# Edge-convolution network: pair rows copied and chosen one group ahead, a fourth gather buffer, and later look-up one-hots on ScalarE

### Which function is being tuned?

```python
def _edge_conv(x, src, dst, w1, bb1, w2, bb2):
    xi = x[dst]
    xj = x[src]
    m = jnp.concatenate([xi, xj - xi], axis=-1)
    h = jax.nn.relu(m @ w1 + bb1) @ w2 + bb2
    agg = jax.ops.segment_sum(h, dst, num_segments=N)
    cnt = jax.ops.segment_sum(jnp.ones((dst.shape[0],), h.dtype), dst, num_segments=N)
    return agg / jnp.maximum(cnt, 1.0)[:, None]
...
for l in range(3):
    x = _edge_conv(x, src, dst, W1[l], b1[l], W2[l], b2[l])
    if l < 2:
        x = jax.nn.relu(x)
return x
...
x = _layernorm(x + _L0_gnn_ref(x, edge_index, ...), axis=-1)
```

### Which lines change?

- The source jobs get a fourth buffer (`JOB_SLOTS = 4`) up to and into the first two rounds of layer 0 (a round is eight groups); later rounds use three. 60 jobs instead of 63 are done ahead of the pairs, 24 of them from the node table. The first two rounds of layer 0 have four jobs, the others three.
- In layer 0 ScalarE copies the pairs of group n + 1 right behind the copy of `feat` of group n, and not behind the ReLUs of n; VectorE chooses those of n + 1 in the stage of n, ahead of its scan, and not at the start of the stage of n + 1.
- For the look-ups of groups 12 to 35 the one-hots are made by ScalarE, in two passes for each half (Square of the difference, then Relu of 1 minus that), in one loop with the loads and stores of `ahead`. VectorE keeps those of groups 0 to 11 and all selections.

```diff
-JOB_SLOTS = 3
+JOB_SLOTS = 4
+LATE_SLOTS = 3
 ROUND = 2 * SLOTS
 EARLY = 36
-BEFORE = 63
+BEFORE = 60
+FULLER = 2
...
+        def late_job(i, j):
+
+            more = i if isinstance(i, int) and i < FULLER else FULLER
+            return BEFORE + i * LATE_SLOTS + more + j
+
+        def late_places(i):
+
+            return (0, 3, 6, 5) if isinstance(i, int) and i < FULLER else (0, 3, 6)
...
-            over_groups(sp, load_round, size=ROUND, peel=2)
+            over_groups(sp, load_round, size=ROUND, first=FULLER, peel=2)
...
                 if not isinstance(n, int) or n < NG // ROUND * ROUND:
-                    for j, at in enumerate((0, 3, 6)):
+                    for j, at in enumerate(late_places(i)):
                         if k == at:
-                            gather_job(jobs * JOB_SLOTS + j, jobs, j)
+                            gather_job(late_job(i, j), jobs, j)
...
-                pe.wait_ge(hot_made, 2 * (g + 1))
+                if isinstance(g, int) and g < LOOK_FIRST:
+                    pe.wait_ge(hot_made, 2 * (g + 1))
+                else:
+                    pe.wait_ge(later_hot_made, 2 * (g - LOOK_FIRST + 1))
...
-            over_groups(act, turn_ahead, count=NEXT_CHUNKS, peel=1)
+            def later_hot(i, k):
+                g = i * SLOTS + k
+                act.wait_ge(hi_spread, g + 1)
+                wait_alone(act, row_found, (g - 1) * T)
+                for a in range(2):
+                    act.activation(look_hot[k % 2][:, a, :], hi_ps[k % 2], ACT.Square, bias=less_parts[:, a:a + 1]).then_inc(hot_squared, 1)
+                for a in range(2):
+                    act.wait_ge(hot_squared, 2 * (g - LOOK_FIRST) + a + 1)
+                    act.activation(look_hot[k % 2][:, a, :], look_hot[k % 2][:, a, :], ACT.Relu, bias=one[:, :], scale=-1.0)\
+                        .then_inc(later_hot_made, 1)
+
+            def hot_and_turn(i, k):
+                later_hot(i + LOOK_FIRST // SLOTS, k)
+                turn_ahead(i, k)
+
+            over_groups(act, hot_and_turn, count=EARLY - LOOK_FIRST, peel=0)
+            for c in range(EARLY - LOOK_FIRST, NEXT_CHUNKS):
+                turn_ahead(c // SLOTS, c % SLOTS)
...
                         act.activation(feat[k % 2][by_copy, 0:span(l, n)], feat_ps[k % 2][by_copy, 0:span(l, n)], ACT.Copy)\
                             .then_inc(feat_copied, 1)
+                    if l == 0 and exists(n + 1):
+                        s_next, use = (k + 1) % SLOTS, i + (k + 1) // SLOTS
+                        act.wait_ge(paired[s_next], 16 * (T // 2) * (use + 1))
+                        act.activation(near_half(0, s_next), paired_rows[s_next][:, :, :], ACT.Copy).then_inc(copied, 1)
...
                                            bias=b1_sb[:, l * HH + h:l * HH + h + 1]).then_inc(hidden_kept, 1)
-                    if l == 0 and exists(n + 1):
-                        s_next, use = (k + 1) % SLOTS, i + (k + 1) // SLOTS
-                        act.wait_ge(paired[s_next], 16 * (T // 2) * (use + 1))
-                        act.activation(near_half(0, s_next), paired_rows[s_next][:, :, :], ACT.Copy).then_inc(copied, 1)
...
             def look_and_ring(i, k):
                 make_ahead((i - LOOK_FIRST // SLOTS) * SLOTS + k, i - LOOK_FIRST // SLOTS, k)
-                look(i, k)
+                select(i * SLOTS + k - 1)
...
+            def choose(n, k):
+
+                wait_alone(dve, copied, n + 1)
+                if not isinstance(n, int) or n >= 2:
+                    wait_alone(dve, feat_copied, n - 1)
+                dve.tensor_copy(same_ps[k % 2], same_prev[:, bass.ds(n * T + 1, T // 2, 2)]).then_inc(same_shown, 1)
+                wait_alone(dve, same_shown, n + 1)
+                dve.copy_predicated(near_half(0, k)[:, 1:T:2, :],
+                                    same_ps[k % 2].unsqueeze(2).broadcast_to([P, T // 2, D]),
+                                    paired_rows[k][:, 0:T:2, :]).then_inc(chosen, 1)
+
+            choose(0, 0)
...
                     n = i * SLOTS + k
-                    if l == 0 and exists(n):
-
-                        wait_alone(dve, copied, n + 1)
-                        wait_alone(dve, feat_copied, n - 1)
-                        dve.tensor_copy(same_ps[k % 2], same_prev[:, bass.ds(n * T + 1, T // 2, 2)]).then_inc(same_shown, 1)
-                        wait_alone(dve, same_shown, n + 1)
-                        dve.copy_predicated(near_half(0, k)[:, 1:T:2, :],
-                                            same_ps[k % 2].unsqueeze(2).broadcast_to([P, T // 2, D]),
-                                            paired_rows[k][:, 0:T:2, :]).then_inc(chosen, 1)
...
                             .then_inc(rows_made, 1)
+                    if l == 0 and exists(n + 1):
+                        choose(n + 1, (k + 1) % SLOTS)
                     m = n - 1
```

More of the change, by code:

```diff
@@ L132, in program @@
         two_parts = sb("two_parts", [P, 2])
+        less_parts = sb("less_parts", [P, 2])
+        one = sb("one", [P, 1])
         line_at = sb("line_at", [P, 1])
@@ L286, in program @@
         hot_made = sem("hot_made")
+        hot_squared = sem("hot_squared")
+        later_hot_made = sem("later_hot_made")
         row_found = sem("row_found")
@@ L470, in _, with finish_job @@
             sp.wait_ge(job_cleared, JOB_SLOTS)
-            def finish_job(m, i, j):
+            def finish_job(m, i, j, slots=JOB_SLOTS):
                 if isinstance(m, int) and m >= NG:
@@ L475, in finish_job @@
                 wait_alone(sp, job_gathered[j], 16 * T * (i + 1))
-                if not isinstance(m, int) or m + JOB_SLOTS < NG:
-                    sp.dma_start(job_idx[j][:, :], src_i[:, cols(m + JOB_SLOTS)]).then_inc(job_idx_loaded[j], 16)
+                if (not isinstance(m, int) or m + slots < NG) and (j < LATE_SLOTS or not isinstance(m, int) or m < late_job(FULLER - 1, 0)):
+                    sp.dma_start(job_idx[j][:, :], src_i[:, cols(m + slots)]).then_inc(job_idx_loaded[j], 16)
                 sp.dma_start(by_group(xj_rows)[bass.ds(m, 1), :, :].rearrange("a p n -> p (a n)"),
@@ L489, in _ @@
             for j in range(JOB_SLOTS):
-                sp.wait_ge(job_stored[j], 16 * -(-(SLOTS - j) // JOB_SLOTS))
+                sp.wait_ge(job_stored[j], 16)
             for k in range(SLOTS):
@@ L500, in load_round @@
                 if k == 0 and (not isinstance(n, int) or n < NG // ROUND * ROUND):
-                    for j in range(JOB_SLOTS):
+                    for j in range(LATE_SLOTS):
                         wait_alone(sp, job_stored[j], 16 * jobs)
-                if isinstance(n, int) and n >= NG // ROUND * ROUND:
-                    sp.wait_ge(job_stored[k], 16 * jobs)
+                if isinstance(n, int) and n >= late_job(NG // ROUND - 1, 0):
+                    sp.wait_ge(job_stored[n - late_job(NG // ROUND - 1, 0)], 16 * (BEFORE // JOB_SLOTS + NG // ROUND))
                 if not isinstance(n, int) or n >= SLOTS:
@@ L509, in load_round @@
                 if not isinstance(n, int) or n < NG // ROUND * ROUND:
-                    for j, at in enumerate((2, 5, 7)):
-                        if k == at:
-                            finish_job(jobs * JOB_SLOTS + j, jobs, j)
-            over_groups(sp, load_round, size=ROUND, peel=2)
+                    for j in range(len(late_places(i))):
+                        if k == (2, 5, 7, 7)[j]:
+                            finish_job(late_job(i, j), jobs, j, LATE_SLOTS if len(late_places(i)) == LATE_SLOTS else JOB_SLOTS)
+                    if isinstance(i, int) and i == FULLER - 1 and k == ROUND - 1:
+                        sp.wait_ge(job_stored[LATE_SLOTS], 16 * (jobs + 1))
+            over_groups(sp, load_round, size=ROUND, first=FULLER, peel=2)
             for l in range(1, L):
@@ L589, in _ @@
             pool.memset(eps[:, :], EPS)
+            pool.memset(one[:, :], 1.0)
+            pool.iota(less_parts[:, :], [[-1, 2]], base=0, channel_multiplier=-2, allow_small_or_imprecise_dtypes=True)
             pool.memset(zeros16[:, :], 0.0)
@@ L690, in _ @@
                 pool.wait_ge(ahead_stored[j], 16 * sum(1 for c in range(NEXT_CHUNKS) if c % SLOTS == j))
-            over_groups(pool, gather_round, size=ROUND, peel=2)
+            over_groups(pool, gather_round, size=ROUND, first=FULLER, peel=2)
             for l in range(1, L):
@@ L763, in look @@
                     spread(g + 2, k % 2)
-            over_groups(pe, look, count=EARLY, peel=1)
+            over_groups(pe, look, count=EARLY, first=LOOK_FIRST // SLOTS, peel=1)
             pe.wait_ge(looked, EARLY * T)
@@ L1237, in look @@
                 g = i * SLOTS + k
-                dve.wait_ge(hi_spread, g + 1)
                 if not isinstance(g, int) or g >= 2:
                     wait_alone(dve, row_found, (g - 1) * T)
+                dve.wait_ge(hi_spread, g + 1)
                 for a in range(2):
```

### What does the profiler show before the change?

One profiled execution on the slowest core, in us unless ns is written; L12 is line 12 of the kernel. 1 busy time (PEld: TensorE's weight loads), 2 busy tenths in 40 slices (PEclk: granted clock), 3 DMA queues, 4 the chain that ended last, 5 costly groups with the idle time before them and its releaser, 6 DMA issues.

```text
span 2317.7 us, 41428 instructions
## 1 busy us (share of the span) xinstructions
PE 1516.1 (65%) x7205; PEld 798.0 (34%) x7205; DVE 1419.1 (61%) x3859; ACT 1280.2 (55%) x2852; POOL 1499.8 (65%) x1592
## 2 busy tenths in 40 slices
PE   6844534767666667676888888868888888830000
PEld 2223422333333333333444444434444444420000
DVE  6986971333343333345777777756666666668877
ACT  6940002444444444444555555546666666668888
POOL 7666777444444544416777777757777777757776
PEclk9977766899999999998999999989999999975555
DMA  8767993333333433324444444435555555545555
GB/s 150 170 168 228 261 249 71 79 85 82 82 84 84 82 83 82 84 55 71 79 80 79 81 79 79 80 65 93 106 106 104 107 106 104 104 107 156 157 152 141
DMA packets 524950, 255.96 MB, mean 110 GB/s; under 512 B 371164, under 2 KB 492769, under 8 KB 524919
## 3 DMA queue, kind: packets, MB, share of 16 engines
q0 software_dynamic: 50400, 64.88, 18.0%
q10 hardware_dynamic: 213078, 111.72, 18.0%
q1 hardware_dynamic: 261440, 79.04, 15.0%
HBM read 150.88 MB, written 103.66 MB: 110 GB/s over the span
## 4 chain that ended last, share of the span: by engine, by line
POOL 27%; PE 23%; issue 20%; DMA 19%; DVE 5%; ACT 2%; ACTq 2%; DVEq 1%; SPq 1%; POOLq 0%
POOL rows L607 21%; PE hidden_ps L852 9%; DMA rows<-edge_rows,idx 8%; PE value_ps L819 6%; PE feat_ps L791 4%; DMA xj_rows<-job_rows 3%; DMA idx<-start_of 3%; DMA job_rows<-x_in,job_idx 3%; POOL job_rows L625 2%; PE back_ps L833 2%; POOL rows L666 2%; POOL job_rows L617 2%; DMA job_rows<-node_table,job_idx 2%; ACT rows L997 1%; PE mask_ps L805 1%
## 5 line engine op out<-in xcount | busy, mean ns | idle before, releaser
L607 POOL DMA_INDIRECT rows<-edge_rows,idx x784 | 741.2, 945 | 285.5 <-issue 227.3
L852 PE MATMUL hidden_ps<-arena,w_sb 128*128 128x512 f32 x1176 | 592.2, 627 | 14.6 <-DVE arena L1298 7.7
L975 ACT ACTIVATE arena<-value_ps,b_sb 64x256 f32<-64x256 f32 x588 | 276.3, 470 | 332.4 <-PE value_ps L819 319.5
L791 PE MATMUL feat_ps<-ident,rows 128*128 128x128 f32 x1176 | 206.6, 302 | 377.3 <-DVE rows L1280 236.9
L992 ACT ACTIVATE arena<-hidden_ps,b_sb 128x512 f32<-128x512 f32 x588 | 395.0, 686 | 59.7 <-PE hidden_ps L852 48.5
L638 POOL DMA_INDIRECT paired_rows<-next_rows,pair_idx x196 | 184.9, 944 | 294.9 <-DMA pair_idx<-dst_word 251.8
L966 ACT ACTIVATE arena<-feat_ps 64x512 f32<-64x512 f32 (+1 forms) x294 | 174.2, 592 | 352.8 <-PE feat_ps L791 327.1
L791 PEld LDWEIGHTS feat_ps<-ident,rows 128*128 128x128 f32 x1176 | 135.2, 149 | 613.5 <-issue 263.5
L819 PE MATMUL value_ps<-arena,w_sb 128*64 128x256 f32 (+1 forms) x2352 | 344.8, 417 | 1.1 <-ACT arena L992 1.1
L1332 DVE TENSOR_TENSOR_SCAN arena<-mask_ps,arena 65x512 f32<-65x512 f32 x196 | 250.0, 1275 | 130.7 <-ACT arena L975 127.6
L852 PEld LDWEIGHTS hidden_ps<-arena,w_sb 128*128 128x128 f32 x1176 | 202.7, 192 | 282.3 <-issue 277.3
(11 more groups left out here) (163 smaller groups left out, 1641.8 us busy)
## 6 DMA issues: line engine op xcount, KB each, us to landing
edge_rows<-made_all ACTq DMA_DIRECT2D x294, 128.0 KB
rows<-edge_rows SPq DMA_DIRECT2D x196, 128.0 KB
rows<-edge_rows,idx POOLq DMA_INDIRECT x980
xj_rows<-job_rows SPq DMA_DIRECT2D x98, 130.0 KB
node_table<-arena ACTq DMA_DIRECT2D x7, 1820.0 KB
rows<-xj_rows SPq DMA_DIRECT2D x98, 130.0 KB, 2.7
edge_rows<-made_all ACTq DMA_DIRECT2D x98, 130.0 KB
arena<-x_in ACTq DMA_DIRECT2D x7, 1792.0 KB, 12.5
```

What stands on the lines that cost most here:

```text
L607: pool.indirect_dma_start(out=places[:, t, :], out_offset=None, in_=table, in_offset=bass.IndirectOffsetOnAxis(ap=idx[k][:, t:t + 1], axis ...
L791: last = pe.transpose(feat_ps[k % 2][:, t:G:T], rows[k][:, t, 1:1 + 2 * D], ident[:, :])
L852: pe.matmul(hidden_ps[:, h, 0:span(l, n)], w1_sb[:, l, h * P:(h + 1) * P], feat[b][:, 0:span(l, n)], start=True, stop=True).then_inc(hidde ...
L975: last = act.activation(value[b][0:D, e * G // 2:e * G // 2 + c], value_ps[e * D:(e + 1) * D, 0:c], ACT.Identity, bias=b2_sb[e * D:(e + 1) ...
```

### How long did it take before?

| | us |
|---|---|
| median of 3 runs | 2311.13 (2310.89 to 2314.18) |
| the profiled execution: time | 2319.47 |
| the profiled execution: span of the records | 2317.7 |
| busy: PE, POOL, DVE, ACT | 1516.1, 1499.8, 1419.1, 1280.2 |
| granted TensorE clock, mean | 0.876 |
| last look-up selected / first pair gather / first turn of layer 0 begins, at | 331.3 / 366.8 / 372.3 |

### Faster or slower?

Change in run time: -11.0%.

| | before | after |
|---|---|---|
| median, us | 2311.77 (2310.89 to 2314.18, 4 runs) | 2058.16 (2056.05 to 2060.15, 4 runs) |
| ratio | | 0.8901, 95% interval 0.8886 to 0.8917 |
| span of the profiled execution, us | 2317.7 | 2056.9 |
| first gather from the node table starts, us | 223.0 | 208.8 |
| first pair gather starts, us | 366.8 | 333.6 |

The kernel is 11% faster. Of the 260.8 us that the span lost, 228.7 lie in layer 0 and 33.2 ahead of it; the rest of the kernel gives back 1.1.

The account below looks back on a forecast made before the run. The prediction took TensorE's 4.69 us a group as layer 0's floor, above GpSimd's 4.4, and assumed 5.2. Gains of 156 in layer 0 and 15 ahead of it, less 5 for look-ups, made 166 us: 2148 us, range 2105 to 2220.

Parts of the forecast that it names:

- The cause: Layer 0: TensorE waits 2.1 us a group in a program-order loop; copying and choosing one group ahead should close this wait.
- The time of a group after the change: Layer 0: a group was to take 5.2 us in place of 6.79.
- the term of 156 us: Layer 0's gain: 98 groups times the fall from 6.79 to 5.2 us a group.
- The 4.69: Layer 0: TensorE's busy time in us a group before the change, taken as the floor.
- The friction: Layer 0: two nearly full engines were to cost some 0.3 us a group, read from layer 1's 5.3 us.
- The 5.2: Layer 0: the us a group taken for the changed kernel, from TensorE's 4.69 floor and some 0.3 of friction.
- What limits now: Layer 0 after the change: GpSimd's gathers at 4.4 us a group come next, with TensorE's 4.69 as the floor.
- The stretch ahead of layer 0: Before layer 0: GpSimd makes 24 instead of 27 jobs, 15 us less; the look-ups may give 5 us back.
- The one-hots: Look-ups ahead of layer 0: moving work from VectorE to ScalarE brings little and may give 5 us back.
- The way to slower that was named: Layer 0: ScalarE stands at the copy for late pairs, 6.9 us a group; look-ups cost 15 more; about 2325 us, slower 0.04.
- The sum itself: Whole kernel: 156 + 15 - 5 = 166 us less, given as 2148 us.

### Why was the prediction wrong: the direction and the cause held, two sizes did not?

The forecast was 2148 us (2105 to 2220); 2058.16 us was measured.

**The cause, right.** The prediction said that TensorE waited in a loop of program order (ReLUs, copy of the pairs, choice, turn) and that copying and choosing one group ahead closes it. This is the main cause of the outcome. TensorE's wait for the choice fell from 194.1 us (between 400 and 1030 us) to 9.2 (between 370 and 770), and layer 0 from 665.6 to 436.9 us. With copy and choice put back alone, and all else of the change kept, layer 0 took 659.2 us and the kernel 2279 us, so they are worth 221 us of the 254. The loop in the kernel before (start us, duration us, what, idle before):

```profile
601.74 0.66 PE L791 MATMUL feat_ps<-ident,rows 128*128 128x128 f32 x4 [2.09 <-DVE rows L1280]
...
603.98 1.98 PE L852 MATMUL hidden_ps<-arena,w_sb 128*128 128x512 f32 x4
...
606.00 0.69 ACT L992 ACTIVATE arena<-hidden_ps,b_sb 128x512 f32<-128x512 f32 x1 [0.17 <-PE hidden_ps L852]
...
606.58 0.41 ACT L997 ACTIVATE rows<-paired_rows 128x256 f32<-128x256 f32 x1
607.37 0.16 DVE L1278 COPY feat_ps<-same_prev 128x2 int32 x1 [0.90 <-ACT rows L997]
...
607.69 0.31 DVE L1280 COPY_PREDICATED rows<-feat_ps,paired_rows 128x128 f32<-128x128 int32 x1 [0.15 <-DVE feat_ps L1278]
...
608.05 0.66 PE L791 MATMUL feat_ps<-ident,rows 128*128 128x128 f32 x4 [2.10 <-DVE rows L1280]
...
614.38 1.07 PE L791 MATMUL feat_ps<-ident,rows 128*128 128x128 f32 x4 [2.10 <-DVE rows L1280]
...
622.27 0.65 PE L791 MATMUL feat_ps<-ident,rows 128*128 128x128 f32 x4 [2.24 <-DVE rows L1280]
```

The hidden product ends at 605.96 us, the last ReLU, the copy and the choice follow one after the other, and the next turn waits for them.

**Both moves are needed, and the scan decides how they go together.** With the copy ahead and the choice at its old place a group took 5.35 us, since the choice stood behind the scan of the group before, and the kernel 2138 us. With the choice ahead and the copy at its old place VectorE stood 2.99 us at the choice with the scan behind it, and the kernel took 2403 us, slower than before the change.

**The time of a group after the change, the step that failed.** The prediction took 5.2 us: TensorE's 4.69 of busy time as the floor, and some friction on top. It was 4.40 in the middle of the layer, 0.8 us less, and over the layer the term of 156 us measured 228.7. Three mistakes lie in it.
- The 4.69 was the mean at a granted clock of 0.92, with groups of both levels in it. At the full level a group is 4.25 us of work: with two of the four gathers left out of every job in layer 0 TensorE was busy 99.8% of the time, at 4.25 us a group. Before the change, in the rows above, the two groups from 601.74 to 608.05 and from 608.05 to 614.38 us began at the full level and took 6.3 us each; the group from 614.38 to 622.27 began with its turn at the half level (1.07 us in place of 0.66) and took 7.9. Such a group came about once in three, so that the mean was 6.79. About 0.5 us a group was the half clock (1.2 in place of 2.4 GHz), and it went with the waits: with copy and choice at their old places the granted clock was 0.91 again. The closed loop gave 6.31 - 4.27 = 2.0 us and the clock 0.5; GpSimd's pace took back 0.1.
- The friction was read from layer 1 (5.3 us a group with four gathers, that is 5.0 of GpSimd), and put on top of TensorE's floor instead of GpSimd's. In layer 0 it did not appear at all: 201 gathers in 250 us are one every 1.244 us, the spacing of back-to-back gathers, with TensorE at 97%.
- The 5.2 is more than the two terms give: 4.69 and 0.3 of friction are 5.0. The other 0.2, which is 20 us over 98 groups, has no row. Only the first 16 groups, with four jobs a round, ran near it: 5.25 us a group from 340 to 420 us (320 matmuls).

**What limits now, half right.** The prediction named GpSimd's 4.4 us as a bound and took TensorE's as the higher one. It is GpSimd, with its 3.5 gathers of 1.244 us a group: with two gathers left out of each job in layer 0, 28 us went (2030 us), and TensorE became the limit at 4.25 us a group.

The Trainium skill, "DMA: Bandwidth & Descriptors", section "Issuing engine by pattern", gives indirect transfers to GpSimd. The trace agrees: all its gathers are issued there, and SyncE and ScalarE issue only plain transfers. By that rule the gathers stay on GpSimd; no run tried another engine.

**The stretch ahead of layer 0, mis-sized.** The prediction had 10 us (15 for three jobs less, 5 lost to the one-hots of ScalarE); it was 33.2. Most of the missing part is the fourth buffer, a term that the prediction left out. Before, GpSimd waited 28.2 us in the gathers of the sources for the stores of earlier jobs, which the prediction did not read:

```profile
POOL job_rows L625 <- DMA xj_rows<-job_rows: 28.2, 13, 4.4
```

With four buffers these waits are 1.2 us:

```profile
POOL job_rows L644 <- DMA xj_rows<-job_rows: 1.2, 4, 0.3
```

Only 14.2 us of them arrived, because GpSimd then stood at the stores of the node table: the one wait of 11.5 us in front of its first gather from that table, at 208.8 us. The timeline does not name what ended it; the view of the stores of the table (L958) does:

```profile
208.79 0.94 POOL L636 DMA_INDIRECT job_rows<-node_table,job_idx  x1 [11.55 <-issue]
...
L958 ACTq DMA_DIRECT2D node_table<-arena x7: 1522/5405/6434, 158.5 to 184.9; - x7
...
who waited for it (us, times):
  POOL job_rows L636: 11.5, 1
```

The other 19.0 us lie between that gather and the first pair gather: 12 gathers less, 15 us, and some 4 us of the same kind of waits. Most of the 15 us are no gain of the kernel, since the same gathers are made within layer 0. With three buffers and 63 jobs ahead, altered together, layer 0 began 27.8 us later and was 11.4 us shorter, and the time was 16.5 us longer in all: of these some 13 fall to the fourth buffer (27.8 less the 15 of the gathers), which no run altered by itself.

**The one-hots, nearly right.** "Bring little" held: with them back on VectorE the kernel took 2055.56 us, the same. The 5 us that they should have cost did not come: the last chunk of `ahead` was done at about 317 us with ScalarE's one-hots and at about 324 with VectorE's, and in both kernels GpSimd made its first pair gather at 333.6.

**The way to slower that was named** (ScalarE standing at the copy for pairs that land late) did not come as a wait in each group: between 370 and 770 us it was 20.8 us in 18 places.

The sum itself is off by little: 2311 less 166 us is 2145 and not 2148.

### What carries over to other kernels?

When engines in program order wait for each other once a group, draw the loop and see that every part of it moves: the copy moved ahead alone gave two thirds of the gain here (2138 us from 2279), the choice moved ahead alone made the kernel slower (2403). For the floor that is left, take the work of a group from a stretch at the full clock, and compare it with each other engine's count times its back-to-back spacing; the larger one is the forecast, and friction goes on top only where a row shows it. Work moved from one stretch into another that the same engine paces gains little: the 12 gathers that left the preparation, 15 us, cost 11 in layer 0.

### What did the runs show of the hardware?

- The granted clock fell where TensorE's gaps were long. In the middle of layer 0 it was 0.99 in the changed kernel (gaps of 0.1 us a group, 4.40 us in all), 1.00 with the choice alone at its old place (gaps of 1.1 us in 5.35), 0.91 with copy and choice at their old places (2.1 us in 6.78), and 0.83 with the copy alone at its old place (2.1 and 0.4 us in a group of 6.96 at the full level). A gap of 1.1 us cost only itself; with the gaps of 2.1 us some groups ran at the half level (1.2 GHz), where the four turning matmuls took 1.07 us in place of 0.66. The Trainium skill, "TensorE: Matmul & The Clock Gate", section "Part 1: The HAM clock gate", says that the throttled state is the default and that activity releases it. The trace of the changed kernel agrees: from 318 to 339 us TensorE ran no matmul and the granted clock was 0.50, from 420 to 700 it was busy 98% of the time at 1.00.
- TensorE ran at 97% and GpSimd without a pause beyond its 0.30 us between gathers, both for the same 250 us, with four buffers of pair rows between them.
